# A graph network's second layer: the dot product formed per edge, 385 columns summed instead of 449, radial weights two groups ahead and gathers three ahead with indices loaded from DRAM

**Profile.** One profiled execution on the slowest core, in us unless ns is written; L12 is line 12 of the kernel. 1 busy time (PEld: TensorE's weight loads), 2 busy tenths in 40 slices (PEclk: granted clock), 3 DMA queues, 4 the chain that ended last, 5 costly groups with the idle time before them and its releaser, 6 DMA issues. The chain is left out here.

```text
span 10104.9 us, 201099 instructions
## 1 busy us (share of the span) xinstructions
PE 8411.3 (83%) x50848; PEld 6312.9 (62%) x50849; DVE 7322.3 (72%) x18020; ACT 3222.4 (32%) x8424; POOL 6459.0 (64%) x6282
## 2 busy tenths in 40 slices
PE   3688888888888888888888888777868888888888
PEld 2577777777777777777777777666633333333335
DVE  5677777777778787777777778665357777777775
ACT  1233333333333333333333333322222222222223
POOL 0677777777777777777777777543037777777773
PEclk8799999999999999999999999988568888898889
DMA  3333333333333333333333333221012222222221
GB/s 52 83 84 86 84 84 84 85 86 84 83 85 86 84 86 84 87 84 82 85 85 84 84 85 86 72 61 43 11 36 57 58 57 58 57 58 57 58 57 47
DMA packets 560366, 724.70 MB, mean 72 GB/s; under 512 B 227876, under 2 KB 334628, under 8 KB 560317
## 3 DMA queue, kind: packets, MB, share of 16 engines
q0 software_dynamic: 225408, 385.00, 17.9%
q1 hardware_dynamic: 334909, 339.11, 12.4%
HBM read 707.62 MB, written 16.06 MB: 72 GB/s over the span
## 5 line engine op out<-in xcount | busy, mean ns | idle before, releaser
L720 POOL DMA_INDIRECT got_dst<-dst_tab,idx x1564 | 1895.1, 1212 | 528.4 <-issue 527.5
L778 PE MATMUL bank_pair<-w_msg,blocks 128*128 128x160 f32 (+2 forms) x15640 | 2213.1, 300 | 11.9 <-DVE blocks L1030 11.9
L1490 POOL DMA_INDIRECT gotf<-f_tab,idx x1568 | 1715.8, 1094 | 736.2 <-issue 604.7
L778 PEld LDWEIGHTS bank_pair<-w_msg,blocks 128*128 128x128 f32 x15640 | 2159.1, 206 | 14.7 <-DVE blocks L1030 14.7
L720 POOL DMA_INDIRECT got_src<-src_tab,idx x1564 | 1603.9, 1025 | 656.9 <-POOL idx L714 358.5
L802 PEld LDWEIGHTS bank_pair<-weights_t,product 128*128 128x128 f32 x12896 | 1495.2, 194 | 309.3 <-issue 294.9
L802 PE MATMUL bank_pair<-weights_t,product 128*128 128x128 f32 x12896 | 1571.9, 281 | 8.9 <-ACT weights_t L929 8.2
L1530 PE MATMUL bank_pair<-val,to_node 128*128 128x449 f32 x3136 | 1471.0, 617 | 3.9 <-DVE val L1633 3.9
L1581 ACT ACTIVATE val<-pre,y_edge 128x160 f32<-128x160 f32 x1568 | 542.9, 417 | 1882.0 <-DVE pre L1621 1655.7
L1530 PEld LDWEIGHTS bank_pair<-val,to_node 128*128 128x128 f32 x3136 | 640.0, 215 | 723.2 <-issue 718.6
L809 PEld LDWEIGHTS bank_pair<-w_val,held 128*128 128x128 f32 x3224 | 433.3, 199 | 932.9 <-ACT held L902 877.2
(11 more groups left out here) (266 smaller groups left out, 12946.2 us busy)
## 6 DMA issues: line engine op xcount, KB each, us to landing
rbf<-in_rbf SPq DMA_DIRECT2D x391, 256.0 KB
dst_bc<-in_dst_rows SPq DMA_DIRECT2D x391, 256.0 KB
y<-in_y SPq DMA_DIRECT2D x391, 128.0 KB
y<-in_y SPq DMA_DIRECT2D x391, 96.0 KB
gotf<-f_tab,idx POOLq DMA_INDIRECT x1568
got_src<-src_tab,idx POOLq DMA_INDIRECT x1564
got_dst<-dst_tab,idx POOLq DMA_INDIRECT x1564
rbf<-in_rbf SPq DMA_DIRECT2D x392, 32.0 KB
```

The source lines that it names most:

```text
L720: pool.indirect_dma_start(out=buf[slot][:, t, :], out_offset=None, in_=table[:, :], in_offset=bass.IndirectOffsetOnAxis(ap=idx[slot][:, c: ...
L778: return nc.tensor.matmul(to, blocks[rows, k, P * t:P * t + P], w_msg[rows, c0:c1], start=start, stop=stop)
L1490: pool.indirect_dma_start(out=got[k % 2][:, t, :], out_offset=None, in_=f_tab[:, :], in_offset=bass.IndirectOffsetOnAxis(ap=idx[k % 2][:, ...
```

**Old kernel.**

| quantity | value |
|---|---|
| median of three runs (lowest, highest) | 10105.03 us (10091.44, 10118.41) |
| the profiled execution: its own time | 10106.95 us |
| the profiled execution: its span | 10104.9 us |
| busy over the span | PE 83%, DVE 72%, ACT 32%, POOL 64% |
| second layer, 8000 to 8500 us: busy | PE 411.60, DVE 360.35, ACT 127.99, POOL 353.25 us |
| granted TensorE clock in that stretch | 0.90 of full speed |

**Computes.**

```python
h = silu(edge_scalars @ (Wfc1 / sqrt(16)))          # (E, 64)
w = h @ (Wfc2 / sqrt(64))                           # (E, 192)
w0, w1, w2, w3 = w[:, :64], w[:, 64:128], w[:, 128:160], w[:, 160:192]
...
e0, e1 = f0[edge_src], f1[edge_src]                 # (E, 64), (E, 32, 3)
sh0, sh1 = edge_attr_sh[:, :1], edge_attr_sh[:, 1:4]
mid0 = w0 * e0 * sh0
mid1 = w3 * einsum('eum,em->eu', e1, sh1) / sqrt(3)
mid2 = w1[:, :, None] * e0[:, :, None] * sh1[:, None, :]
mid3 = w2[:, :, None] * e1 * sh0[:, :, None]
# per target node: mean of each mid over its edges
scal, vec = concatenate([n0, n1], 1), concatenate([n2, n3], 1)
alpha = scal @ Wa * a * inv96
out_s = scal @ Wl2_s * a * inv96
out_v = einsum('num,uv->nvm', vec, Wl2_v) * a[..., None] * inv96
x = x + (sc + alpha * concatenate([out_s, out_v], 1))
```

**Modification.** The products of the gathered vectors with `y` are formed first (`along`), their three components added, and the sum multiplied by `w3`: 32 columns in `val` in place of 96. `SUM` falls from 448 to 384, so that `w_last` and `node2` have three blocks of 128 rows in place of three and a half. `make_hidden` runs two groups ahead and stands between the products. There are four buffers for indices and for gathered rows; SP loads the indices of a group from DRAM four groups ahead, and GpSimd gathers three groups ahead without a copy. The semaphore `value` is gone; `product` is now counted at the end of a group's products. Five counters that only count passed waits are shared by both layers.

```diff
-SUM = CS + 3 * CV + 3 * CS + 3 * CV
+SUM = CS + 3 * CV + 3 * CS + CV
...
-        k = D + 3 * CS + CV * x
-        out += [(k, s[64:96, :], 0), (k, a[64:96, :], CS)]
+    k = D + 3 * CS
+    out += [(k, s[64:96, :], 0), (k, a[64:96, :], CS)]
...
+                def load_idx(i, k):
+                    sp.dma_start(idx[k][:], group_of(A["idx"], i * 4 + k)[:, 0:TILES]).then_inc(s[f"idx{k}"], 16)
...
                     if not (fixed and g + 2 >= NG_PAD):
                         load_y(i + (k + 2) // 4, (k + 2) % 4)
+                    if not (fixed and g + 4 >= NG_PAD):
+                        wait_apart(sp, s[f"got{k}"], i * 64 + 64, s["tick_s"])
+                        load_idx(i + 1, k)
...
                     if steady:
-                        wait_apart(pool, s[f"got{k % 2}"], i * 128 + k // 2 * 64, s["tick"])
-                    pool.tensor_copy(idx[k % 2][:], idx_all[:, bass.ds(g, 1), 0:TILES].rearrange("p a c -> p (a c)")).then_inc(s["indexed"], 1)
-                    wait_apart(pool, s["indexed"], g + 1, s["tick"])
-                    if steady:
-                        wait_apart(pool, s["product"], g - 1, s["tick"])
+                        wait_apart(pool, s["product"], g - 3, s["tick"])
+                    wait_apart(pool, s[f"idx{k}"], i * 16 + 16, s["tick"])
                     for t in range(TILES):
                         pool.indirect_dma_start(
...
-                    if not (fixed and g + 1 >= NG_PAD):
-                        gather(i + (k + 1) // 4, (k + 1) % 4, not (fixed and g == 0))
+                        for first in range(3):
+                            gather(0, first, False)
+                    if not (fixed and g + 3 >= NG_PAD):
+                        gather(i + (k + 3) // 4, (k + 3) % 4, not (fixed and g == 0))
...
-                    dve.tensor_tensor(o[:, :, D + CS:2 * D].rearrange("p t (x c) -> p t x c", x=3),
-                                      w[:, :, 160:192].unsqueeze(2).broadcast_to(by_x), vec_in, ALU.mult).then_inc(s["product"], 1)
-                    dve.wait_ge(s["product"], g + 1)
+                    dve.wait_ge(s[f"y{k}"], i * 16 + 16)
+                    y = y_edge[k][:, :, 1:4].unsqueeze(3)
+                    dve.tensor_tensor(along[:], vec_in, y.broadcast_to(by_x), ALU.mult).then_inc(s["along"], 1)
+                    if not (isinstance(g, int) and g + 2 >= NG_PAD):
+                        make_hidden(i + (k + 2) // 4, (k + 2) % 4)
                     if not (isinstance(g, int) and g < 4):
                         dve.wait_ge(s["window_sum"], g - 3)
-                    dve.wait_ge(s[f"y{k}"], i * 16 + 16)
-                    y = y_edge[k][:, :, 1:4].unsqueeze(3)
+                    dve.wait_ge(s["along"], g * 3 + 1)
+                    dve.tensor_tensor(along[:, :, 0, :], along[:, :, 0, :], along[:, :, 1, :], ALU.add).then_inc(s["along"], 1)
+                    dve.wait_ge(s["first_half"], g + 1)
                     dve.tensor_tensor(val[k][:, :, D:D + 3 * CS].rearrange("p t (x c) -> p t x c", x=3),
                                       o[:, :, D:D + CS].unsqueeze(2).broadcast_to([P, TILES, 3, CS]),
                                       y.broadcast_to([P, TILES, 3, CS]), ALU.mult)
-                    dve.tensor_tensor(val[k][:, :, D + 3 * CS:SUM].rearrange("p t (x c) -> p t x c", x=3),
-                                      o[:, :, D + CS:2 * D].rearrange("p t (x c) -> p t x c", x=3),
-                                      y.broadcast_to(by_x), ALU.mult).then_inc(s["value"], 1)
+                    dve.wait_ge(s["along"], g * 3 + 2)
+                    dve.tensor_tensor(along[:, :, 0, :], along[:, :, 0, :], along[:, :, 2, :], ALU.add).then_inc(s["along"], 1)
+                    dve.wait_ge(s["along"], g * 3 + 3)
+                    dve.tensor_tensor(val[k][:, :, D + 3 * CS:SUM], along[:, :, 0, :], w[:, :, 160:192], ALU.mult).then_inc(s["product"], 1)
...
                         make_hidden(0, 0)
-                    if not (fixed and g + 1 >= NG_PAD):
-                        make_hidden(i + (k + 1) // 4, (k + 1) % 4)
+                        make_hidden(0, 1)
                     products(i, k)
...
-        rows_of = (P, P, P, SUM - 3 * P)
+        rows_of = (P, P, P)
...
-                    nc.scalar.activation(turned[t % 2][:, 0:3, :], pT[t % 2][:, 0:3, :], ACT.Copy)
-                    nc.scalar.activation(turned[t % 2][0:rows_of[3], 3, :], pT[t % 2][0:rows_of[3], 3, :],
-                                         ACT.Copy).then_inc(S["turned_copied"], 1)
+                    nc.scalar.activation(turned[t % 2][:], pT[t % 2][:, 0:3, :], ACT.Copy).then_inc(S["turned_copied"], 1)
```

More of the change, by code:

```diff
@@ L108, in program @@
     w_fc2 = sb("w_fc2", [P, 192])
-    w_last = sb("w_last", [P, 4, QW - 1])
+    w_last = sb("w_last", [P, 3, QW - 1])
     attr = sb("attr", [P, NT])
@@ L294, in _ @@
                 dve.tensor_scalar(w_last[96:128, 2, :], w_last[96:128, 2, :], R3 / 64.0, None, ALU.mult)
-                dve.tensor_scalar(w_last[0:64, 3, :], w_last[0:64, 3, :], R3 / 64.0, None, ALU.mult)
                 chain.step(dve.tensor_tensor(scale4[:], scale4[:], fac4[:], ALU.mult))
@@ L443, in _ @@
                     project_pe(pe, c, node_of[c % 2], w_n0s, w_n0v, S)
+    ticks = {n: sem(n) for n in ("tick", "tick_s", "tick_v", "tick_a", "tick_p")}
     layer0(nc, ctx, A, locals())
@@ L520, in layer0 @@
         "far", "logit_turned", "top", "highest", "shifted", "peak_kept", "rescale", "weights", "factors",
-        "weights_turned", "weights_copied", "window_sum", "win_scaled", "merged", "tick", "tick_s", "tick_v", "tick_a",
-        "tick_p", "more_far", "more_spread", "more_top", "more_step", "more_shifted", "more_weights", "more_factors",
+        "weights_turned", "weights_copied", "window_sum", "win_scaled", "merged", "more_far", "more_spread", "more_top", "more_step", "more_shifted", "more_weights", "more_factors",
         "more_turned", "more_copied", "more_sum", "more_held", "more_projected", "more_scaled", "more_added", "more_rescale", "zeroed", "step", "span", "meta")}
+    s.update(K["ticks"])
     with ExitStack() as sx:
@@ L1346, in layer1 @@
     s = {n: ctx.enter_context(nc.semaphore("l1_" + n)) for n in (
-        "rbf0", "rbf1", "y0", "y1", "y2", "y3", "got0", "got1", "indexed", "raw", "tanh", "hidden", "weight",
-        "by_y0", "first_half", "product", "value", "window_sum", "pair_sum", "merged", "more_masks", "more_sum", "more_added",
-        "zeroed", "meta", "step", "tick", "tick_s", "tick_v", "tick_p", "span", "more_step")}
+        "rbf0", "rbf1", "y0", "y1", "y2", "y3", "got0", "got1", "got2", "got3", "idx0", "idx1", "idx2", "idx3", "raw", "tanh", "hidden", "weight",
+        "by_y0", "first_half", "along", "product", "window_sum", "pair_sum", "merged", "more_masks", "more_sum", "more_added",
+        "zeroed", "meta", "step", "span", "more_step")}
+    s.update(K["ticks"])
     with ExitStack() as sx:
@@ L1429, in _ @@
                     chain.end()
-        idx = [tmp(f"idx1{i}", [P, TILES], I32) for i in range(2)]
-        got = [tmp(f"gotf{i}", [P, TILES, D]) for i in range(2)]
+        idx = [tmp(f"idx1{i}", [P, TILES], I32) for i in range(4)]
+        got = [tmp(f"gotf{i}", [P, TILES, D]) for i in range(4)]
         rbf = [tmp(f"rbf{i}", [NB, GE]) for i in range(2)]
@@ L1437, in layer1 @@
         pre = tmp("pre", [P, TILES, 320])
+        along = tmp("along1", [P, TILES, 3, CV])
         to_node = [tmp(f"to_node1{i}", [P, TILES, P]) for i in range(2)]
@@ L1463, in step @@
                     if fixed and g == 0:
+                        for n in range(4):
+                            load_idx(0, n)
                         for n in range(2):
@@ L1472, in step @@
                     if not (fixed and g < 2):
-                        wait_apart(sp, s["value"], g - 1, s["tick_s"])
+                        wait_apart(sp, s["product"], g - 1, s["tick_s"])
                         wait_apart(sp, s["by_y0"], g - 1, s["tick_s"])
@@ L1483, in gather @@
                     if steady:
-                        wait_apart(pool, s[f"got{k % 2}"], i * 128 + k // 2 * 64, s["tick"])
-                    pool.tensor_copy(idx[k % 2][:], idx_all[:, bass.ds(g, 1), 0:TILES].rearrange("p a c -> p (a c)")).then_inc(s["indexed"], 1)
-                    wait_apart(pool, s["indexed"], g + 1, s["tick"])
-                    if steady:
-                        wait_apart(pool, s["product"], g - 1, s["tick"])
+                        wait_apart(pool, s["product"], g - 3, s["tick"])
+                    wait_apart(pool, s[f"idx{k}"], i * 16 + 16, s["tick"])
                     for t in range(TILES):
                         pool.indirect_dma_start(
-                            out=got[k % 2][:, t, :], out_offset=None, in_=f_tab[:, :],
-                            in_offset=bass.IndirectOffsetOnAxis(ap=idx[k % 2][:, t:t + 1], axis=0)
-                        ).then_inc(s[f"got{k % 2}"], 16)
```

(26 more changed lines are left out.)

**Estimate beforehand.** It took GpSimd to pace the second layer's loop, falling from 6.45 to 5.85 us per group: 235 us over 392 groups, plus about 13 us in the last stage. 10105 - 248 gave about 9860 us, range 9760 to 9970.

**After the run.** Slower: a run takes 1.9% more time than it did.

| quantity | before | after |
|---|---|---|
| median of eight runs each (lowest, highest), us | 10107.77 (10091.44, 10131.44) | 10300.45 (10269.08, 10324.28) |
| ratio, 95% interval | | 1.0188 (1.0172 to 1.0205) |
| span of the profiled execution, us | 10104.9 | 10281.4 |
| first mask of the second layer to the start of the last stage, us | 2541.0 | 2756.3 |
| last stage, to the end of VectorE's last operation, us | 99.8 | 61.3 |

The kernel became slower by 1.9%. The loop lost 215 us, the last stage gained 38.5; the difference, 177 us, is that of the spans. The lines of the kernel after that answer to the earlier trace rows, groups by line in 7700 to 9900 us: busy us, mean ns of one, then idle time of the engine before them and what ended it.

The account below looks back on a forecast made before the run.

Parts of the forecast that it names:

- GpSimd paces the loop.: Second layer's loop before the change: gathers, index copy and idle time on GpSimd make the whole 6.45 us period per group.
- The copy and its 0.89 us are removed, so GpSimd needs 5.7 us and the loop 5.85.: Second layer's loop: copy and most of the wait behind it go; 0.6 us times 392 groups saves 235 us.
- gathers stretch by 0.1 us beside denser VectorE work: GpSimd's gathers: the same VectorE work in a shorter period adds 0.1 us per group, 5.7 to 5.8.
- VectorE gains little and needs about 5.4 us.: VectorE per group: one 547 ns operation goes, three small ones come, merge columns 449 to 385; about 5.4 us with gaps.
- The three small operations: VectorE's two new adds and a product of 128 elements per group, estimated at about 0.2 us each.
- The rival that the prediction named, VectorE's own chain growing to 6.6 us: Dependent small operations and longer stretched gathers bring VectorE to 6.6 us per group, giving 10150 us; chance of slower 0.04.
- Looking two and three groups ahead hides stretches of low clock.: Second layer's loop: working further ahead covers stretches of low clock; no separate size given, loop taken as 5.85 us.
- The last stage gains about 13 us.: Last stage: one of four blocks per tile goes, including a 0.26 us ScalarE copy, 49 times; about 13 us.
- The ScalarE copy that the prediction counted: Last stage: a 0.26 us ScalarE copy removed with the fourth block, 49 times, within the 13 us gain.

**Why the prediction was wrong.**

The prediction was 9860 us, 2.4% faster; the kernel took 10300 us, 1.9% slower.

**The main cause.** The change took away the pause that GpSimd made after every four gathers when it copied the next indices and waited for its own copy. With a meaningless memset and a wait for it put ahead of each group's gathers, and nothing else altered, the changed kernel took 10035.27 us instead of 10300.45 (0.9928 of the kernel before instead of 1.0188); with that pause ahead of every second group only, 10227.76. In the kernel before, taking away the copy alone (indices loaded by SP, which is SyncE) cost 1.6%; with the loads kept and a copy put back it cost nothing (1.0005).

What the traces show behind it: without a pause eight to twelve gathers follow each other, and the semaphore updates that VectorE and ScalarE wait for from TensorE are recorded microseconds after the ends that the profile models for the matmuls (52% of them more than 0.5 us after, 1.8% before). VectorE starts late, at the mask `to_node`, whose buffer TensorE's window sum of two groups earlier must have read; so it releases buffers and values late, and GpSimd and TensorE wait for it. VectorE's idle time in front of the mask, in 7700 to 9800 us, falls and rises with the times: 556.1 us in the changed kernel, 518.0 with the pause ahead of every second group, 370.4 with it ahead of each.

**"GpSimd paces the loop."** This was right for the kernel before: 6.45 us per group, all GpSimd's, and the profile names no wait for another engine.

**"The copy and its 0.89 us are removed, so GpSimd needs 5.7 us and the loop 5.85."** This is the step that failed. As GpSimd's own time it was even cautious: the four gathers take 4.09 us and the idle time before them that the view puts down to no other engine 1.25, together 5.34; that gathers stretch by 0.1 us beside denser VectorE work did not come (1.022 us after, 1.094 before). But 517.8 us of waiting for VectorE's last operation of a group came, over 315.5 groups (7700 to 9900 us), 1.64 us each, which makes the 6.97 us measured there, to 0.01. The step priced an idle stretch on one engine as pure cost and took the other engines' times as independent of it. The profile before could not show the opposite, because no run of gathers in it is longer than four.

**"VectorE gains little and needs about 5.4 us."** The size was right, some terms were not. The three small operations took 0.284 to 0.288 us, not 0.2; the rows before, 690 ns for 512 elements and 547 for 384, would have given 0.26 for 128. The durations of VectorE's operations add up to 5.30 us per group, against 5.07 before. The prediction read this sum as busy time; as the operations overlap a little, VectorE is busy 4.69 us per group (1410.38 us over 301 groups), against 4.64 before. The rival that the prediction named, VectorE's own chain growing to 6.6 us, has the right side and the wrong road: VectorE's work hardly grew; it stood idle for 583.7 us in front of the mask that waits for TensorE, 1.85 us per group against 0.84 before.

**"Looking two and three groups ahead hides stretches of low clock."** The opposite came: the granted clock in the loop fell from 0.90 to 0.82, while TensorE stood idle 1.7 us per group instead of 1.2. It did not by itself make the loss: TensorE's busy time per group is 5.24 us after (1577.75 us for 300.8 groups) and 5.29 before (1721.27 us for 325.1). The lower clock took back what the 64 columns less in each window sum saved.

**"The last stage gains about 13 us."** It gained 38.5: the right side and the wrong engine. By the rows before, TensorE limits that stage: it was busy 95.5 of the 104 us from 10001 us on, and ScalarE waited for it. TensorE's work on the fourth block, which went, is the product with `w_last`, 27.1 us, and the transpose, 13.5, together 40.6, which is near the gain. The ScalarE copy that the prediction counted took 12.6 us beside it.

**The parts.** Put in one after the other, in the order dot product, early radial product, gathers with their indices, the ratio to the kernel before goes 1.0081, 0.9874, 1.0188. The dot product alone loses, since it signals the end of the use of the gathered rows later: GpSimd waits 285 us. The radial product two groups ahead gains 2.1% of the time before: TensorE's wait for it in front of the weights, 418.4 us, falls away (250.5 us of waiting for the group's last product stand there instead), and GpSimd waits for VectorE no more. The gathers' part then loses 3.1%. Without the early radial product the same gathers' part costs nothing that can be told (1.0100 against 1.0081). There VectorE holds GpSimd up, and nearly all runs of gathers stay at four with 2.4% of the updates late: the pause comes by another road, as far as the trace tells; no run separates it. The first two parts with the old gathers took 9993.82 us, which is the gain that the change held.

**What rivals fell.** SP's index loads as the cause: with VectorE copying the indices and no loads, the changed kernel still took 10207.67 us and 49% of the updates were late; with loads and a pause the kernel before lost nothing (10099.06 us, 1.0005). The loads may account for the rest, 0.8%, in the changed kernel; that was not isolated. Gathering three groups ahead as the cause: with one group ahead, missing copy alone, the loss was 1.6% already. Gathers three groups ahead by themselves on the kernel before weren't tried. Denser gathers that slow VectorE's own operations: its product of 512 elements took 690 ns before and 683 after.

**What stays open.** Why TensorE's updates are late in runs of gathers. That they go with the runs is read from the traces; that the pause decides the time is shown; that the lateness is the link between them is the reading that fits both, not a separate proof. The modelled ends of matmuls can't tell a late update from a matmul that itself ended late. In one case in the changed kernel's trace the update of a window sum with its modelled end at 8528.05 us was recorded at 8533.14, and TensorE had started its next matmuls at 8530.59, 2.5 us before that; this speaks for a late update. So does that VectorE's and ScalarE's updates came 0.01 us after their ends in the same stretch.

Nor is the length of the runs all of it: with a pause per group 35% of the updates were still late, in a kernel that gathers at a denser rate than the one before, and with the old gathers under the other two parts 22%. And that a pause lets held updates through isn't shown. In the changed kernel 64% of the late updates are recorded 1 to 2.5 us after the last gather of a run, where 14% of the time lies, but GpSimd often stands still there because it waits for VectorE, which waits for the update. With the pause put back per group, where GpSimd waits for VectorE seldom (76.9 us in all), the share is 28%, and 25% of the time lies there. Whether the pause works through the spacing of GpSimd's instructions or of their transfers wasn't separated either.

The Trainium skill's "Perfetto Trace Analysis", section "Summary: the profiler window per engine type", says that TensorE's reported end is an estimate and that a semaphore's way to the other engines is not in the reported window. The traces fit this, and can't tell the two apart: the update is recorded 0.05 us after that estimate in the mean in the kernel before, and 1.96 us after it in the changed one.

**What to carry to other kernels.**

An idle stretch on the engine that paces a loop is not free time until it is known what else happens in it: before removing it, remove it alone and look at whether the other engines' waits stay what they were. A wait whose releaser the view calls "remote", behind an instruction whose modelled end is long past, can be the sign of a late signal; set the semaphore's event against that end before blaming the work. When several changes go together, time them apart: here a gain of 2.1% (the radial product two groups ahead) was buried under a loss of 3.1% (the gathers without the pause).

**What the runs showed of the hardware.**

- While GpSimd issued indirect gathers without a gap, TensorE's semaphore updates were recorded late: 52% more than 0.5 us after the modelled end in the changed kernel against 1.8% before, idle time of VectorE behind them up to 8.8 us at once. VectorE's and ScalarE's updates were not late, 0 of 1205 and 0 of 315. In the kernel with only the copy removed, 6% of TensorE's were late up to the fourth gather of a run, 97% from the seventh on.
- In that kernel the late updates came in gaps of the transfers: a median of 4.94 us before the next packet of the gathers' queue, against 0.3 us for random moments. Elsewhere the traces don't repeat it: 0.68 us against 0.28 in the changed kernel, 0.03 against 0.24 with the pause put back per group.
- In the changed kernel a pause of about 1.2 us, memset included, after every four gathers was worth 2.6%; one after every eight was worth 0.7%.
- A gather of 128 rows of 640 bytes occupies GpSimd 0.94 to 1.74 us, its successor starts 0.30 us later, and a wait on GpSimd's own last operation makes that 0.89 us (1.05 behind the memset). In the kernel before, the 110 gathers with next to no VectorE operation beside them took at most 0.98 us, the 616 with one beside them nearly all the while 1.19 us in the mean; that VectorE's work is the cause wasn't tried.
